# A new time table, a fourth residual buffer, reordered first loads and K's placement on GpSimd in a fused audio tower

**Trace summary.** The page is one execution under the profiler, slowest core; times in us unless marked ns, Lnnn a source line. Parts: engine busy times, 40 slices in busy tenths (PEclk is TensorE's granted clock), DMA queues, the critical chain, the costliest instruction groups (busy, mean ns, idle before and its releaser), DMA issues. The chain is left out here.

```text
span 3498.1 us, 62237 instructions
## 1 busy us (share of the span) xinstructions
PE 3310.9 (95%) x22896; PEld 2453.5 (70%) x22896; DVE 2177.3 (62%) x5470; ACT 1567.8 (45%) x3268; POOL 246.8 (7%) x462
## 2 busy tenths in 40 slices
PE   5699999999999999999999999999999999999987
PEld 4566777777777776777776677777677777677754
DVE  4366665667666567676566676666666656766552
ACT  1245444555444454444454444454544455544443
POOL 1000000000000000000000000000000000000000
PEclk9799999999999999999999999999999999999996
DMA  2222443332343333334333334333234333234330
GB/s 98 41 63 51 84 83 66 70 72 55 74 84 76 66 69 66 60 84 83 66 67 63 58 84 84 66 70 66 51 84 83 70 66 75 56 70 82 74 72 28
DMA packets 209859, 243.09 MB, mean 69 GB/s; under 512 B 23234, under 2 KB 191766, under 8 KB 209176
## 3 DMA queue, kind: packets, MB, share of 16 engines
q1 hardware_dynamic: 208456, 235.45, 33.2%
q10 hardware_dynamic: 1104, 3.67, 0.3%
HBM read 78.94 MB, written 8.26 MB: 25 GB/s over the span
## 5 line engine op out<-in xcount | busy, mean ns | idle before, releaser
L1156 DVE TENSOR_REDUCE row_max<-score 126x2 f32<-126x504 f32 x1536 | 985.9, 678 | 191.7 <-PE score L674 180.1
L896 ACT ACTIVATE room<-prob 126x504 f32<-126x504 f32 x1536 | 830.6, 593 | 379.4 <-PE prob L700 366.4
L674 PE MATMUL score<-kT,qT 62*126 62x252 f32 x3072 | 519.2, 322 | 67.0 <-DMA qT<-q_lo 34.2
L700 PE MATMUL prob<-qT,kT 64*126 64x252 f32 x3072 | 516.7, 322 | 24.3 <-ACT room L896 17.3
L674 PEld LDWEIGHTS score<-kT,qT 62*126 62x126 f32 x3072 | 332.4, 187 | 248.9 <-issue 104.5
L700 PEld LDWEIGHTS prob<-qT,kT 64*126 64x126 f32 x3072 | 338.3, 186 | 214.8 <-ACT room L896 145.8
L774 PE MATMUL front<-experts,hidT 128*126 128x256 f32 x1024 | 247.4, 390 | 0.0
L715 PE MATMUL back<-room,vaug 126*32 126x252 f32 x3584 | 239.9, 386 | 0.9 <-ACT room L896 0.9
L597 PE MATMUL front<-values,gelT 128*126 128x256 f32 x1024 | 236.4, 379 | 0.0
L1294 POOL TENSOR_SCALAR var<-mv 126x2 f32<-126x2 f32 x192 | 41.9, 218 | 2604.9 <-DVE mv L988 2604.9
L774 PEld LDWEIGHTS front<-experts,hidT 128*126 128x126 f32 x1024 | 186.0, 189 | 35.9 <-issue 0.2
(11 more groups left out here) (175 smaller groups left out, 4985.2 us busy)
## 6 DMA issues: line engine op xcount, KB each, us to landing
experts<-in_fw SPq DMA_DIRECT2D x128, 512.0 KB, 5.0
kT<-k_hi SPq DMA_DIRECT2D x384, 126.0 KB, 3.7
qT<-q_hi SPq DMA_DIRECT2D x384, 126.0 KB, 4.0
kT<-k_lo SPq DMA_DIRECT2D x192, 126.0 KB, 3.6
qT<-q_lo SPq DMA_DIRECT2D x192, 126.0 KB, 4.2
out<-hf SPq DMA_DIRECT2D x32, 252.0 KB
xs<-in_x SPq DMA_DIRECT2D x32, 128.0 KB, 2.2
qT<-maxT SPq DMA_DIRECT2D x192, 15.8 KB
```

What stands on the lines that cost most here:

```text
L674: last = pe.matmul(score_bank[n % 2][0:TT, tt * TP:(tt + 1) * TP], qT[i][r:r + MAX_ROW, p, tt * TT:(tt + 1) * TT], kT[i][r:r + MAX_ROW, p, ...
L700: last = pe.matmul(prob_bank[n % 2][0:TT, tt * TP:(tt + 1) * TP], kT[i][r:r + HW, p, tt * TT:(tt + 1) * TT], qT[i][r:r + HW, p, :], start= ...
L896: act.activation(probs[:, n % RING, :, :], prob_bank[n % 2][0:TT, 0:2 * TP].rearrange("p (k t) -> p k t", k=2), ACT.Exp, scale=SCALE[st]). ...
L1156: dve.tensor_reduce(row_max[SET_N[c, st] % 2][:, :, h], score_bank[n % 2][0:TT, 0:2 * TP] .rearrange("p (t k) -> p t k", t=2), AX.X, ALU.m ...
```

**Starting point.**

| What | Value |
|---|---|
| Median of 3 runs | 3501.55 us (3495.04 to 3507.02) |
| The profiled execution: its time, its span | 3499.91 us, 3498.1 us |
| TensorE matmul busy | 3310.9 us, 95% of the span |
| VectorE, ScalarE, GpSimd busy | 2177.3 us (62%), 1567.8 us (45%), 246.8 us (7%) |
| One clip between 300 and 3,250 us (560 of the conv's 640 matmuls, 28 clips) | 105.4 us |
| TensorE idle from 0 to 200 us, and from 3,250 us to the end | 64.7 us, 45.6 us |
| Mean granted TensorE clock | 0.978 |

**Computes.**

```python
h = relu(conv5(x, W) + b); h = gamma * (h - running_mean) * rsqrt(running_var + eps) + beta
a = layernorm(h) @ keys.T                    # 1024 parameter tokens
h = h + gelu(a / l2(a) * sqrt(1024)) @ values
h = h + lora_top2_of_8(layernorm(h))         # routed rank-16 product
h = h + attention16(layernorm(h), Wq, Wk, Wv)        # set 0: 16 heads of 16
# a pre-norm block, n1 = ln(h): two more attentions of 16 heads, mixed by a softmax over the clip's mean
h2 = h_n + sum_m p[m] * (attention16(n1, m) @ wo[m] + bo[m])     # sets 1 and 2
# top 2 of 8 expert MLPs, chosen per clip
h = h + h2 + sum_k p[k] * (gelu(ln(h2) @ fw1[e_k]) @ fw2[e_k])
```

**Modification.**

- PLAN is replaced, with PERIOD 1037 in place of 1204. In it the two heads of a pair have the same time in `score` and in `attend`, and modulo the period nearly all pairs of attends share their time with a pair of scores: 24 runs of four heads in a period. The times order the stages; they are no waits.
- FRONT, the list of products that use the front banks, is replaced.
- The residual rows `hf` have four buffers in place of three. To make room, `product` and `diagonal` share one tile, with a wait between the two reductions that write it and a wait for the `spread` of the clip before.
- ScalarE's first loads (key rows, keys, head weights) move to SyncE, behind the conv's loads and the first clip's x. The batch norm's variance has a semaphore of its own, and GpSimd clears the tables before it takes the root.
- `place_k` moves from SyncE to GpSimd.

```diff
+STREAMS = 4
-PERIOD = 1204
+PERIOD = 1037
 PLAN = """
-    x_load@0 x_columns_out@1108 x_columns@1189 conv.0@1209 conv.1@1243 batch_norm@1261 norm_token.1@1416
...
-    rows_token.3@2450 n3@2455 n3_out@2458 lok.0@2472 hik.0@2501 k.0@2508 hiq.0@2522 loq.0@2522 q.0@2563 v.0.0@2668
-    score.0.0@2683 score.0.1@2683 score.0.2@2685 v.0.1@2686 score.0.3@2687 score.0.4@2688 score.0.5@2706
...
-    store@5013
+    x_load@0 x_columns@1057 conv.0@1098 conv.1@1099 batch_norm@1107 norm_token.1@1108 n1@1154 rows_token.1@1163
...
+    n3@1963 lok.0@1987 hik.0@1997 k.0@2004 place_k.0@2010 q.0@2093 loq.0@2105 v.0.0@2168 v.0.1@2169 score.0.0@2196
+    score.0.1@2196 place_q.0@2212 hiq.0@2224 score.0.2@2227 score.0.3@2227 score_out.0.0@2227 score_out.0.1@2229
+    score_out.0.2@2279 score_out.0.3@2280 score.0.4@2285 score.0.5@2285 score_out.0.4@2328 score.0.6@2338
...
+    max_columns.1@4015 logits_exp.0@4018 logits_out0@4019 score_out.2.3@4019 score.2.4@4023 score.2.5@4023
+    score_out.2.4@4026 score_out.2.5@4026 v_out.2@4031 mix_weights@4034 attend_out.1.0@4041 attend.1.0@4045
+    attend.1.1@4045 score.2.6@4045 score.2.7@4045 score_out.2.6@4078 score_out.2.7@4088 score_out.2.8@4089
+    score_out.2.9@4096 attend.1.2@4136 attend.1.3@4136 score.2.8@4136 score.2.9@4136 score_out.2.10@4167
...
+    expert_sum_out.0@5178 expert_sum.0.1@5187 expert_sum_out.1@5194 expert_sum.1.1@5197 store@5197
 """
-        hf = [sb(f"hf{i}", [TT, 2, D]) for i in range(3)]
+        hf = [sb(f"hf{i}", [TT, 2, D]) for i in range(STREAMS)]
-        product = sb("product", [TT, 2, D])
-        diagonal = sb("diagonal", [TT, 2, TT])
+        shared = sb("shared", [TT, D])
+        product = shared
+        diagonal = shared[:, 0:2 * TT].rearrange("p (t q) -> p t q", t=2)
...
             # SyncE
-                load(bn_root, "bn_var", conv_in)
+                load(bn_root, "bn_var", bn_var_in)
                 def weights():
+                    sp.dma_start(key_rows, inp["key_rows"][:, :, :]).then_inc(key_rows_in, 16)
+                    load(keys, "keys", keys_in)
                     load(values, "values", token_in)
                     load(route, "route", token_in)
                     load(routed, "routed", token_in)
+                    for st in range(SETS):
+                        sp.dma_start(heads_w[st], inp["qkv_w"][:, st, :, 0:2 * D]).then_inc(heads_in, 16)
...
             # ScalarE
-                act.dma_start(key_rows, inp["key_rows"][:, :, :]).then_inc(key_rows_in, 16)
-                act.dma_start(keys[:, :, :], inp["keys"][:, :, :]).then_inc(keys_in, 16)
-                for st in range(SETS):
-                    act.dma_start(heads_w[st], inp["qkv_w"][:, st, :, 0:2 * D]).then_inc(heads_in, 16)
...
             # VectorE
                 def gram_out(c):
                     ps = filled(dve, c, "gz")
                     wait_nth(dve, inv_root_ready, "gram_out", c - 1)
+                    filled(dve, c - 1, "sp")
                     for tt in range(2):
-                        last = dve.tensor_tensor_reduce(product[:, tt, :], ps[0:TT, tt * D:(tt + 1) * D], nf[:, tt, :],
+                        last = dve.tensor_tensor_reduce(product[:, :], ps[0:TT, tt * D:(tt + 1) * D], nf[:, tt, :],
                                                         1.0 / NTOK, 0.0, ALU.mult, ALU.add, mean_sq[:, tt:tt + 1])
+                        if tt == 0:
+                            link(last)
...
             # GpSimd
-                pool.wait_ge(const_ready, 4)
-                pool.wait_ge(conv_in, 16 * 6)
-                link(pool.tensor_scalar(bn_root[:, :], bn_root[:, :], EPS, None, ALU.add))
...
                 for i in range(TABLES):
                     last = pool.memset(qT[i][:, :, :].bitcast(F32), 0.0)
                 last.then_inc(tables_zero, 1)
+                pool.wait_ge(const_ready, 4)
+                pool.wait_ge(bn_var_in, 16)
+                link(pool.tensor_scalar(bn_root[:, :], bn_root[:, :], EPS, None, ALU.add))
...
+                def place(c, st, w, table, parts):
+                    i = table_of((c, st))
+                    last = set_before(SETS_RUN, SET_N, (c, st), TABLES)
+                    if last is not None:
+                        pool.wait_ge(shifted_full, max(NTH["attend"][last + (h,)] for h in range(H)))
+                    wait_read(pool, c, f"{w}{st}")
+                    for j in range(2):
+                        for s, part in enumerate(parts):
+                            pool.dma_start(table[i][HW * j + s:HW * j + s + CORE:SLOTS, :, :].bitcast(F32),
+                                         part[:, j, :].bitcast(F32)).then_inc(placed[w][i], 16)
+                def place_k(c, st):
+                    place(c, st, "k", kT, (hi["k"], lo["k"], hi["k"]))
...
                 walk({"norm_token": norm_token, "norm_mix": norm_mix, "norm_last": norm_last, "gram_out": gram_out,
-                      "residual": residual})
+                      "residual": residual, "place_k": place_k})
```

More of the change, by code:

```diff
@@ new lines @@
+    x_load@0 x_columns@1057 conv.0@1098 conv.1@1099 batch_norm@1107 norm_token.1@1108 n1@1154 rows_token.1@1163
+    x_columns_out@1169 gram@1181 gram_out@1216 n1_out@1233 diagonals@1264 spread@1293 spread_out@1328 keys.0@1341
+    keys.1@1348 keys.2@1362 keys.3@1363 keys_out.0@1386 keys_out.1@1386 token_values.0.0@1388 keys_out.2@1411
+    keys_out.3@1411 token_values.0.1@1446 token_values.1.0@1449 token_values.1.1@1471 token_values_out@1472
+    norm_token.2@1485 rows_token.2@1530 n2@1628 n2_out@1649 route@1670 route_out@1685 gates@1689 gap_exp@1700
@@ new lines @@
+    ceg_columns_out@1770 ceg_columns@1772 ffn@1887 ffn_out@1921 norm_token.3@1923 rows_token.3@1946 n3_out@1961
+    n3@1963 lok.0@1987 hik.0@1997 k.0@2004 place_k.0@2010 q.0@2093 loq.0@2105 v.0.0@2168 v.0.1@2169 score.0.0@2196
+    score.0.1@2196 place_q.0@2212 hiq.0@2224 score.0.2@2227 score.0.3@2227 score_out.0.0@2227 score_out.0.1@2229
+    score_out.0.2@2279 score_out.0.3@2280 score.0.4@2285 score.0.5@2285 score_out.0.4@2328 score.0.6@2338
+    score.0.7@2338 score_out.0.5@2345 v_out.0@2369 score_out.0.6@2381 score_out.0.7@2382 score_out.0.8@2461
@@ new lines @@
+    score.0.8@2482 score.0.9@2482 score.0.10@2486 score.0.11@2486 score_out.0.9@2499 score_out.0.10@2500
+    score_out.0.11@2505 score.0.12@2525 score.0.13@2525 score.0.14@2549 score.0.15@2549 score_out.0.12@2553
+    score_out.0.13@2560 score_out.0.14@2567 place_max.0@2568 score_out.0.15@2583 max_split.0@2584 max_columns.0@2670
+    max_columns_out.0@2712 attend.0.0@2780 attend.0.1@2780 attend.0.2@2782 attend.0.3@2782 attend_out.0.0@2782
+    attend_out.0.1@2782 attend_out.0.2@2782 attend_out.0.3@2784 attend.0.4@2792 attend.0.5@2792 attend_out.0.4@2792
@@ new lines @@
+    attend_out.0.5@2798 attend_out.0.6@2809 attend_out.0.7@2815 attend_out.0.8@2836 attend.0.6@2839 attend.0.7@2839
+    weigh.0.0@2844 attend_out.0.9@2845 attend_out.0.10@2850 weigh_out.0.0@2868 attend_out.0.11@2869
+    weigh_out.0.1@2876 attend_out.0.12@2880 attend.0.8@2881 attend.0.9@2881 attend_out.0.13@2881
+    attend_out.0.14@2908 attend_out.0.15@2909 attend.0.10@2933 attend.0.11@2933 weigh.0.1@2938 attend.0.12@2955
+    attend.0.13@2955 weigh_out.0.2@2972 weigh_out.0.3@2976 context.0.0@2977 attend.0.14@2986 attend.0.15@2986
@@ new lines @@
+    weigh.0.2@2986 context_out.0.0@2990 weigh.0.3@2992 context.0.1@3004 context_out.0.1@3019 norm_mix.4@3020
+    rows_mix.4@3030 norm_mix.5@3032 rows_mix.5@3058 n4@3372 place_k.1@3390 n4_out@3402 k.1@3421 lok.1@3434 q.1@3447
+    hik.1@3470 loq.1@3482 hiq.1@3535 place_q.1@3557 k.2@3583 place_k.2@3607 score.1.0@3624 score.1.1@3624
+    score_out.1.0@3626 score_out.1.1@3628 place_q.2@3630 lok.2@3661 score_out.1.2@3662 q.2@3668 hik.2@3675
+    place_max.1@3675 score_out.1.3@3676 hiq.2@3679 score.1.2@3682 score.1.3@3682 score.1.4@3698 score.1.5@3698
@@ new lines @@
+    loq.2@3708 score_out.1.4@3712 score_out.1.5@3719 score_out.1.6@3777 score_out.1.7@3790 v.1.0@3802
+    score_out.1.8@3804 score_out.1.9@3805 v.1.1@3813 v_out.1@3814 score.1.6@3817 score.1.7@3817 score.1.8@3819
+    score.1.9@3819 score.1.10@3829 score.1.11@3829 score_out.1.10@3853 score_out.1.11@3858 score.1.12@3876
+    score.1.13@3876 score_out.1.12@3886 score.1.14@3918 score.1.15@3918 max_columns_out.1@3919 score_out.1.13@3919
+    mean0@3925 score_out.1.14@3934 score_out.1.15@3938 score_out.2.0@3941 score.2.0@3970 score.2.1@3970 v.2.0@3978
@@ new lines @@
+    score_out.2.1@3980 v.2.1@3991 score.2.2@3992 score.2.3@3992 logits.0@4005 max_split.1@4008 score_out.2.2@4009
+    max_columns.1@4015 logits_exp.0@4018 logits_out0@4019 score_out.2.3@4019 score.2.4@4023 score.2.5@4023
+    score_out.2.4@4026 score_out.2.5@4026 v_out.2@4031 mix_weights@4034 attend_out.1.0@4041 attend.1.0@4045
+    attend.1.1@4045 score.2.6@4045 score.2.7@4045 score_out.2.6@4078 score_out.2.7@4088 score_out.2.8@4089
+    score_out.2.9@4096 attend.1.2@4136 attend.1.3@4136 score.2.8@4136 score.2.9@4136 score_out.2.10@4167
```

(77 more changed lines are left out.)

**Forecast.** The prediction took TensorE to bound the kernel: 3,501.6 us, less 96 (3.0 us per clip over 32 clips), less 12 at the start, plus 30 for fill and drain, gave 3,424 us. It predicted 3,425 us, range 3,350 to 3,520.

**Outcome.** The kernel now needs 0.52% less time.

The change made the kernel faster by half a per cent: 3,484.5 us (3,483.3 to 3,487.7) against 3,503.5 us, ratio 0.9948 with a 95% interval of 0.9937 to 0.9959. The forecast was 3,425 us. The profiled execution spans 3,481.8 us, and its mean granted TensorE clock is 0.945 where it was 0.978.

The account below looks back on a forecast made before the run.

Parts of the forecast that it names:

- Merging scores and attends into runs saves 2.0: TensorE's matmul order: each merged run of four scores and four attends saves 0.20 us, counted as 2.0 us per clip.
- Idle falls by 1.0 us: TensorE's steady stretch: Q issued sooner, a fourth buffer and new bank order loosen waits, winning 1.0 us per clip.
- TensorE's clock stays at full rate: Steady stretch: TensorE seen busy 1,366.61 of 1,400 us at the full clock; no term for a clock change.
- The conv's loads first win 12 us: Kernel start: conv's loads share DMA engines with ScalarE's weight loads; putting them first should win about 12 us.
- A life of 3.99 periods in place of 3.18 costs 30 us in fill and drain: Kernel ends: a clip spans more periods, so fill and drain idle, 65 and 46 us, grows by some 30 us.
- K's transfers off SyncE's queue let Q come earlier: Scores' wait for Q's lower part, 18.8 us over 28 clips: Q's transfers should be issued sooner, 0.7 us per clip.
- The way to the slower side: GpSimd issues slowly, K's tables late, norms' roots queue: 2 us lost per clip, 3,565 us; chance of slower 0.17.
- the forecast's own 18 us for the ends: Kernel's start, fill and drain: the forecast sum's 12 us won by earlier loads against 30 us more idle.

**Why the forecast of 3,425 us was wrong, and what was right in it.**

The forecast counted on 3.0 us won per clip (1.0 of idle, 2.0 by a cheaper order of the matmuls), and 0.43 us came. The 2.57 us that are missing are 1.3 us of idle, which grew where it should have shrunk, and 1.26 us of TensorE's clock, which the forecast took to stay at full rate.

The main cause of the small gain is this clock, and one wait stands behind both. The new table leaves TensorE idle some 2.5 us in the 12 us that end with the transposes of n5, the stage that turns the last norm's rows for the experts; nearly half of it is one wait of 1.15 us for VectorE to write these rows. About the end of that wait, in every clip, the granted clock falls from 2.4 to 1.2 GHz for 7 to 10 us (236 us of the 2,850 us from 300 to 3,150 us, 3.4 us in the kernel before). With two useless matmuls in that wait, which put nothing off, the clock stayed at 0.99 and the kernel took 3,450.3 us in place of 3,484.5: the falls cost 34 us, 1.26 us per clip, and the whole of it was won in the stretch behind n5 (37.55 us in place of 38.94). Behind the wait in turn is a collision: GpSimd adds the residual while VectorE writes those rows, and the two instructions that write them take twice their time together (836 ns each on average, in place of 411). With the addition held back until the rows were written, the wait fell to 0.3 us and the kernel took 3,450.1 us.

The Trainium skill, "TensorE: Matmul & The Clock Gate", section "A second HAM failure mode: psum-queue depth-cycling", says that short idle times between groups of matmuls, if they are frequent enough, make the clock swing between its two levels. The trace agrees: no named wait in these stretches is over 1.2 us, and the clock fell in every clip.

Point by point, in us per clip:

- *Merging scores and attends into runs saves 2.0.* Right. A run of four heads held the engine 0.67 us. The period fell by 0.43 although idle rose by 0.3 and the falls of the clock took 1.26; what remains for the order is 0.43 + 0.3 + 1.26 = 2.0. Read directly over 26 clips, scores and attends held TensorE, without the idle time among them, for 22.4 us per clip before and for 20.4 us after, some 4 us of these at half clock; with the two useless matmuls, at nearly full clock, it was 19.7 us. So the order is worth 2.0 to 2.7 us. About 12 of the 24 pairs of attends stood next to scores before, as forecast, and 23 do now.
- *Idle falls by 1.0 us, as K's transfers leave SyncE's queue and the buffers and banks loosen.* Wrong, and the first step that failed. The wait for Q went as forecast (18.8 to 1.7 us over 28 clips), but the forecast read only which old waits would go. The table also put n5 closer behind the last `wo` products (6.9 us behind their start, 8.4 before), and GpSimd's residual addition on top of the rows that n5 needs. Idle went from 2.6 to 2.9 us.
- *TensorE's clock stays at full rate.* This was not argued, and the sum took it for granted: the profile before showed 1.00 for 1,400 us. This is the second step that failed, and at 1.26 us per clip it cost as much as the first.
- *The conv's loads first win 12 us.* Right: TensorE worked 26.96 us in the first 40 us in place of 16.07, 10.9 us more; with the loads and K's placement alone changed it was 27.08 us.
- *A life of 3.99 periods in place of 3.18 costs 30 us in fill and drain.* Mis-sized: span less 31 periods fell by 2.9 us, so with the 10.9 us won at the start the longer life cost about 8 us. The 22 us that the forecast had too much here hid part of what the other two steps had too little.
- *K's transfers off SyncE's queue let Q come earlier.* Wrong cause: with K's placement back on SyncE the wait for Q was still gone, and the kernel took 3,494.6 us (0.9984 of the kernel before, in place of 0.9948). The way to the slower side, GpSimd holding K's tables back, is real, but with the old table: there, with only the loads and K's placement changed, the kernel took 4,039.6 us. It came by GpSimd's order, a norm's root waited for ahead of the placement, and not by slow issue (0.53 to 0.59 us each). Its price of 3,565 us was 2 us times 32 clips on today's time, without the forecast's own 18 us for the ends.

Open are three things: the rest of the idle (the attends' wait for ScalarE, 15.4 us over 28 clips, and two waits of 0.4 us on the way to n5), the falls that remained when the addition was held back and small matmuls were put at the three waits ahead of n5, of which one stayed (3,445.8 us, at a clock of 0.98), and what the bank list and the fourth buffer are worth, which no run changed alone. That idle time at n5 brings the clock down is shown by the useless matmuls that kept it up; how much idle time it takes is not shown.

**What to carry to other kernels.**

When TensorE bounds a kernel, read the granted clock beside its busy share: a wait of 1.2 us that looks like 1% of a clip, on top of some shorter ones, halved the clock behind it here, and useless matmuls in that wait made the kernel 1% faster. Keep them shorter than the wait: five in place of two, 2.27 us long, gave all of the gain back (3,488.5 us). Ask of a new order which chains it makes shorter than their own latency, not only which waits it removes. An engine that works in order, GpSimd here, can take on transfers where the table places them ahead of work that waits; behind such work they cost this kernel 15%.

**What the runs showed of the hardware that was not expected.**

- VectorE's 126 x 256 fp32 subtract-and-scale took 0.41 us alone and on average 0.84 us beside GpSimd's 126 x 512 addition, one of the two instructions up to 1.30 us, the other unharmed at 0.40. The addition took 1.25 us beside them, and 1.26 to 1.28 us when it was held back. The Trainium skill, "SBUF — State Buffer", section "SBUF: two separate sides", says that the two engines share one pair of ports, which VectorE needs for some of its instructions, as a lock that is held for a whole instruction; the trace agrees, in that one instruction is held up and not both slowed alike.
- Time at half clock is not lost in proportion: 188 us less of it from 300 to 3,150 us came with 1.26 us per clip, 34 us in all. One part of the reason is that TensorE then waits longer for VectorE and ScalarE (0.8 us more per clip for row_max and room); the rest was not traced.
- GpSimd's issue of a placement transfer was busy for 0.53 to 0.59 us, and its transfers landed 3.9 to 4.1 us after issue, like Q's, issued by SyncE in the same kernel (3.9 to 4.1 us); K's own had landed after 3.6 to 3.7 us when SyncE issued them.
